# Knot convolutions of a graph network: the corner weights reach the vector engine through PSUM

**Profile.** The page is one execution under the profiler, slowest core; times in us unless marked ns, Lnnn a source line. Parts: engine busy times, 40 slices in busy tenths (PEclk is TensorE's granted clock), DMA queues, the critical chain, the costliest instruction groups (busy, mean ns, idle before and its releaser), DMA issues. The chain is left out here.

```text
span 13607.5 us, 113519 instructions
## 1 busy us (share of the span) xinstructions
PE 4979.0 (37%) x28365; PEld 4353.7 (32%) x28365; DVE 3540.6 (26%) x4329; ACT 1585.4 (12%) x3647; POOL 9720.2 (71%) x9976
## 2 busy tenths in 40 slices
PE   2222223211112211111811111275555567555555
PEld 1111112111112111111411111265555566555554
DVE  3332223111112211111511111243333332333334
ACT  0000001100001000000400000150000024000001
POOL 7777777777777777777277777647777764777776
PEclk5555555555555555555755555587878778777776
DMA  3222222222222222222422222387777767777775
GB/s 80 60 60 60 60 60 53 64 64 65 65 65 60 61 65 65 64 65 64 164 64 65 65 64 65 86 288 212 216 214 212 213 214 272 211 215 213 214 213 134
DMA packets 1033857, 1639.01 MB, mean 120 GB/s; under 512 B 274097, under 2 KB 736595, under 8 KB 1033715
## 3 DMA queue, kind: packets, MB, share of 16 engines
q0 software_dynamic: 418944, 941.80, 29.1%
q1 hardware_dynamic: 611553, 692.60, 15.2%
q10 hardware_dynamic: 3218, 3.20, 0.1%
HBM read 1106.06 MB, written 530.65 MB: 120 GB/s over the span
## 5 line engine op out<-in xcount | busy, mean ns | idle before, releaser
L443 POOL DMA_INDIRECT arena<-knot_table,idx_now x3126 | 3057.5, 978 | 1179.8 <-issue 1092.9
L1152 DVE TENSOR_TENSOR_SCAN scanned<-keep,scanned,PS 128x512 f32<-128x512 bf16 x1170 | 1493.3, 1276 | 6623.0 <-PE PS L819 6582.8
L819 PE MATMUL PS<-ident,plain_rows 128*128 128x128 f32 x3136 | 851.6, 427 | 6432.6 <-DMA plain_rows<-in_x_dram,idx_now 1615.0
L825 PE MATMUL PS<-ident,arena 128*128 128x128 f32 x12544 | 2121.7, 348 | 1809.4 <-DVE arena L1135 1809.4
L819 PEld LDWEIGHTS PS<-ident,plain_rows 128*128 128x128 f32 x3136 | 560.3, 217 | 6722.6 <-issue 6722.5
L825 PEld LDWEIGHTS PS<-ident,arena 128*128 128x128 f32 x12544 | 2058.4, 261 | 1872.8 <-issue 1872.7
L443 POOL DMA_INDIRECT plain_rows<-in_x_dram,idx_now x1563 | 1635.2, 1046 | 526.3 <-issue 445.2
L443 POOL DMA_INDIRECT plain_rows<-rel_table,idx_now x1563 | 1477.5, 945 | 686.8 <-issue 649.0
L443 POOL DMA_INDIRECT plain_rows<-h_table,idx_now x1563 | 1494.0, 956 | 512.9 <-issue 460.5
L443 POOL DMA_INDIRECT plain_rows<-x_table,idx_now x1563 | 1476.3, 945 | 517.1 <-issue 456.6
L1135 DVE TENSOR_TENSOR arena<-arena,basis 128x512 f32<-128x512 f32 x1568 | 994.9, 695 | 2669.1 <-DMA arena<-knot_table,idx_now 2669.1
(11 more groups left out here) (139 smaller groups left out, 2165.7 us busy)
## 6 DMA issues: line engine op xcount, KB each, us to landing
scanned_rows<-turned_rows SPq DMA_DIRECT2D x1176, 256.0 KB
knot_table<-arena SPq DMA_DIRECT2D x196, 800.0 KB, 3.6
keep<-keep_sum SPq DMA_DIRECT2D x1568, 64.0 KB, 2.7
rel_table<-arena SPq DMA_DIRECT2D x98, 512.0 KB, 3.6
keep<-keep_max SPq DMA_DIRECT2D x784, 64.0 KB, 4.8
arena<-knot_table,idx_now POOLq DMA_INDIRECT x3126
plain_rows<-in_x_dram,idx_now POOLq DMA_INDIRECT x1563
plain_rows<-h_table,idx_now POOLq DMA_INDIRECT x1563
```

The costliest lines, as they stand in the source:

```text
L443: pool.indirect_dma_start(into[:, t * width:(t + 1) * width], None, tables[c], bass.IndirectOffsetOnAxis(ap=idx_now[:, k, h, j:j + 1].bitc ...
L819: last = nc.tensor.transpose(turn_ps[k][:, j * P:(j + 1) * P], v[:, j, :], ident[:, :])
L825: last = nc.tensor.matmul(turn_ps[k][:, j * P:(j + 1) * P], v[:, j, s, :], ident[:, :], start=(s == 0), stop=(s == CORNERS - 1))
L1152: V.tensor_tensor_scan(scanned[:, k, :], keep[:, k, :], turn_ps[k], init, *ops).then_inc(s_scanned[k], 1)
```

**Timings so far.**

| what | value |
|---|---|
| time, median of 3 runs | 13634.05 us (13619.8 to 13635.74) |
| the profiled execution: its own time | 13609.23 us |
| its span in the trace | 13607.5 us |
| GpSimd busy | 9720.2 us (71%) |
| TensorE matmul busy | 4979.0 us (37%) |
| VectorE busy | 3540.6 us (26%) |
| ScalarE busy | 1585.4 us (12%) |
| the multiplies of `weigh`, L1135 | 1568, first at 9076.5 us, last at 13449.0 us |

**Reference program.**

```
xk = jnp.einsum('ni,kio->nko', x, W)          # 25 rows of 64 for each node
v = pseudo * (K - 1); bot = jnp.floor(v); frac = v - bot
for s0 in (0, 1):
    for s1 in (0, 1):
        b0 = frac[:, 0] if s0 else 1.0 - frac[:, 0]
        b1 = frac[:, 1] if s1 else 1.0 - frac[:, 1]
        idx = jnp.clip(bot[:, 0] + s0, 0, K - 1) + K * jnp.clip(bot[:, 1] + s1, 0, K - 1)
        msg = msg + (b0 * b1)[:, None] * xk[src, idx]
agg = jax.ops.segment_max(msg, dst, num_segments=N)
out = agg + x @ root + bias
```

**Modification.** ScalarE gets a new step, `stage_weights`, which copies the 8 x 4 corner weights of a group (32 floats per partition) from `basis` in SBUF to one of two PSUM tiles, `weight_ps[k]`. `weigh` takes its weights from there; the gathered rows that it reads and the weighted rows that it writes stay in SBUF. A new pair of semaphores orders the copy and the multiplies. The copy for pair i + 1 stands on ScalarE behind the copy of the turned rows, and it waits for the multiplies of pair i with the same k.

```diff
+        weight_ps = [PS[:, 4 + k, 0:BOX * CORNERS] for k in range(2)]
...
+        s_weights_in_ps = pair("corner_weights_staged")
...
+            def stage_weights(c, i, k):
+
+                n = max_use(c, i)
+                wait_for(act, s_weighted[k], n)
+                act.nop(nofuse=True)
+                nc.scalar.copy(weight_ps[k].rearrange("p (b s) -> p b s", s=CORNERS),
+                               basis[:, bass.ds(2 * i + k, 1), :, :].rearrange("p g b s -> p (g b) s")
+                               ).then_inc(s_weights_in_ps[k], 1)
...
                     if not (isinstance(i, int) and (i, k) == (0, 0)):
                         take_back(*before(i, k))
+                    if MODE[c] == MAX and not (isinstance(i, int) and i == GP - 1):
+                        stage_weights(c, i + 1, k)
...
+                if MODE[c] == MAX:
+                    for h in range(PARTS):
+                        act.wait_ge(s_tabc[h], NT * (TABLE_OF[c] + 1))
+                    for k in range(2):
+                        stage_weights(c, 0, k)
                 pairs(act, edge_step, c, GP, SETUP_PAIRS if c == 1 else 0)
...
                     dve.wait_ge(s_rows_in[c // 3][k], rows_with(c, i, k))
+                    dve.wait_ge(s_weights_in_ps[k], max_use(c, i) + 1)
                     wait_for(dve, s_turned[k], n)
-                    w = basis[:, bass.ds(2 * i + k, 1), :, :].rearrange("p g (h j) s -> p h (g j) s", h=2)
+                    w = weight_ps[k].rearrange("p (h j s) -> p h j s", h=2, s=CORNERS)
```

**Effect.** Change in run time: -0.88%.

The changed kernel took 13513.75 us (median of 4 runs, 13502.12 to 13514.47), against 13634.45 us for the kernel before in the same comparison. The ratio is 0.9912, with a 95% interval of 0.9895 to 0.9929, so between about 97 and 143 us were saved. The forecast was 13470 us with a range of 13440 to 13560. In a later comparison on one chip the kernel before took 13619.95 us (19 runs), so its own level moves by some 15 us from one set of runs to the next.

The account below looks back on a forecast made before the run. The prediction took GpSimd's gathers to bound the knot convolutions: 13634 us less about 165 us (0.43 us for each of 2 x 196 groups), with perhaps 1 us of added cost, gives about 13470 us, range 13440 to 13560.

Parts of the forecast that it names:

- GpSimd sets the pace, VectorE and ScalarE have slack: Knot convolutions: GpSimd's gathers set the pace; VectorE idles 6.66 us before each group's multiplies, so a ScalarE copy costs nothing itself.
- The stretch comes from reading both operands from SBUF: Gathers under the multiplies last 1.33 us instead of 0.95 because VectorE reads both operands from SBUF, which the change ends.
- 0.43 us less for each group, about 165 us: Knot gathers speed up from 1.305 to 1.25 us each, saving 0.43 us for each of 2 x 196 groups.
- The one gather that the prediction timed: Gather under the multiplies in convolution 4: 1.33 us instead of 0.95, its successor 1.64 us later.
- The strongest case against: VectorE's SBUF traffic still blocks GpSimd; longer PSUM-reading multiplies stretch a second gather by 0.2 us: about 13710 us; slower 0.05.
- The argument brought against it: The scan, reading one operand from PSUM, covers a gather of 0.95 us without stretching it.

**Why the prediction was right, and which term was too large.**

**The main cause.** The kernel became faster because VectorE's multiplies no longer hold up GpSimd's gathers. GpSimd's gather instructions set the pace of the knot convolutions, at 1.25 us each. Before, 266 of the 3126 knot gathers started while a multiply with both inputs in SBUF ran, and were held until it was nearly over, 0.37 us each, about 99 us in all. After the change no gather is held by a multiply, and GpSimd's busy time in these gathers fell by 98.1 us (978 to 947 ns each). The stretch from the first to the last knot gather fell by 100.5 us, from 4381.6 to 4281.1 us.

**"GpSimd sets the pace, VectorE and ScalarE have slack": right.** VectorE's multiplies became only 14 ns shorter (681 ns each, 695 ns before; 23 us in all, less than a quarter of the gain, on an engine that sat idle for 2590.8 us ahead of them), ScalarE got 392 copies of 0.20 us more, and the time fell by more than 97 us all the same. Joining the four multiplies of a group to two with the weights in SBUF (the same reads and sizes, another order of the products) shows it from the other side: VectorE's multiplies took 66 us less, and the kernel 220 us more, because each held GpSimd for longer.

**"The stretch comes from reading both operands from SBUF": right, and shown.** With the same copy on ScalarE made into SBUF instead of PSUM, the kernel took 13631.51 us, 1.0008 times the kernel before (0.9999 to 1.0018), with gathers of 981 ns. With the weights in PSUM even multiplies of double length stretched no gather (948 ns on average, 13523.65 us). The gather takes its row numbers from SBUF, which no run here varies. The Trainium skill, page "SBUF — State Buffer", section "Who interferes with whom", says that a VectorE instruction with two SBUF inputs contends with a GpSimd instruction that reads SBUF, since its second input comes through the read interface that the two share. By that rule the input has to leave SBUF, not merely `basis`; the trace agrees, with 981 ns for the copy in SBUF and 947 ns for the copy in PSUM. That a multiply's hold lasts for one instruction is shown too: the waiting gather is let go 0.30, 0.57 and 1.10 us after the start of a multiply of 256, 512 and 1024 elements, 0.12 us before that multiply's recorded end.

**"0.43 us less for each group, about 165 us": the term that was too large.** The sum took the mean pace of a gather, 1.305 us, less the pace of an undisturbed one, 1.25 us, and gave the whole difference to the multiplies. Only about half of it was theirs. Means over busy and idle time show it: the gathers' excess was 978 - 945 = 33 ns, and the idle time's was 330 - 300 = 30 ns. The second part comes for the most part from pauses of about 3 us, 26 of them among the knot gathers of both kernels, which the change did not touch (79 us in all after the change, 82 us before). The arithmetic was also a little off: 1.305 - 1.25 over eight gathers and 392 groups is 172 us, not 165. The mean pace fell to 1.274 us, not to 1.25. The multiplies' part alone, 33 ns x 3126 = 103 us, would have given 13634 - 103 = 13531 us; 13513.75 us was measured. The one gather that the prediction timed lasted 1.33 us instead of 0.95, and 0.38 us for its group went well with 0.43; but 126 of the 392 groups have no stretched gather, and the mean over all groups is 0.25 us. That the measured time still lay inside the range is not because the size was right: 121 us were gained of the 165, and the range was wide enough on that side.

**The strongest case against: no sign of it.** It had VectorE's reads and writes of the gathered and weighted rows block GpSimd as before, and multiplies that read PSUM last longer. With one input in PSUM the reads and writes don't block it, at either length of the multiply, and the multiplies took 681 ns instead of 695. The argument brought against it, that a scan with one input in PSUM lets a gather start beneath it unstretched, pointed the right way; in the rows that gather outlasts the scan by 0.28 us, so it was under it for its larger part only.

**What stays open.** What the 3 us pauses are: the profile puts them down to GpSimd's own issue, they come after every 112th recorded gather in all six traces, and no run here changes them. By medians the gain was 121 us against the 100.5 us in the knot stage of the traces; the interval (97 to 143 us) holds both, and against the 19 later runs of the kernel before it would be 106 us. In the trace 8.4 us of the difference were gained before the first knot gather, where the kernels do the same work. The profiled execution of the changed kernel ran its first 2200 us at a granted clock of 1.00 instead of 0.50 there, but that this is the reason isn't shown.

**What to carry to other kernels.**

Where GpSimd's instructions set the pace, look at the lengths of one form of them, not only at their sum: rows of 0.95 us with some of 1.3 to 1.5 us among them, each under a VectorE instruction with both inputs in SBUF, are the sign. Look at what else VectorE runs there too: a cast with its one input in SBUF also held gathers here. Move the smaller of the two inputs to PSUM with an engine that has time (0.20 us on ScalarE here); shortening the VectorE instructions helps little, as more gathers then meet one (15 us here), and joining them does harm (220 us). Before pricing a stretch, split the mean into busy and idle parts and give the cause only the part in which its mark is seen.

**What the runs showed of the hardware that was not expected.**

Under the multiplies with both inputs in SBUF, the hold lasts until 0.12 us before the recorded end of the one that was running, whatever its length: 0.417 - 0.30, 0.69 - 0.57 and 1.225 - 1.10 us for 256, 512 and 1024 elements. At the opening of the first knot convolution three gathers are held under other instructions of VectorE, in the changed kernel as before:

```profile
9054.06 0.99 DVE L1289 CAST w_parts<-H 64x1600 bf16<-64x1600 f32 x1 [37.49 <-DMA H<-in_L_gnn_W_dram]
9054.25 1.92 POOL L445 DMA_INDIRECT arena<-knot_table,idx_now  x1 [0.30 <-issue]
9055.06 0.99 DVE L1290 CAST w_parts<-H 128x1600 bf16<-128x1600 f32 x1
9056.09 1.82 DVE L1291 TENSOR_TENSOR H<-H,w_parts 128x1600 f32<-128x1600 f32 x1
9056.48 2.58 POOL L445 DMA_INDIRECT arena<-knot_table,idx_now  x1 [0.30 <-issue]
9057.95 0.99 DVE L1292 CAST w_parts<-H 128x1600 bf16<-128x1600 f32 x1
9058.97 1.82 DVE L1293 TENSOR_TENSOR w_parts<-H,w_parts 64x1600 bf16<-64x1600 f32 x1
9059.36 2.25 POOL L445 DMA_INDIRECT arena<-knot_table,idx_now  x1 [0.30 <-issue]
```

The last gather starts 0.39 us into a subtraction with both inputs in SBUF and is stretched by 2.25 - 0.945 = 1.31 us, and 0.39 + 1.31 = 1.70 us is again 0.12 us less than 1.82 us. The other two don't follow that rule. A cast has one input, here in SBUF, and yet the first gather lasts 1.92 us under nothing but two casts; the second one lasts 2.58 us, beyond the end of the subtraction that it started under. Both end 0.12 us after the recorded end of the cast that runs last over them (9056.17 against 9056.05, 9059.06 against 9058.94). So a single input in SBUF doesn't make every VectorE instruction harmless to a gather, and a gather can be held by two instructions in a row. Which property of the cast holds it, no run here separates.

How soon after the multiply the gather starts decides who waits. In the kernel before, a gather that started up to 0.045 us after the first multiply of its group was not held, and from 0.046 us on it was. Here one that started 0.02 us after it was not held, and one that started 0.06 us after it was:

```profile
9097.46 2.59 DVE L1135 TENSOR_TENSOR arena<-arena,basis 128x512 f32<-128x512 f32 x4 [6.87 <-DMA arena<-knot_table,idx_now]
9097.48 0.94 POOL L443 DMA_INDIRECT arena<-knot_table,idx_now  x1 [0.30 <-issue]
...
9107.42 2.54 DVE L1135 TENSOR_TENSOR arena<-arena,basis 128x512 f32<-128x512 f32 x4 [6.17 <-DMA arena<-knot_table,idx_now]
...
9107.48 1.45 POOL L443 DMA_INDIRECT arena<-knot_table,idx_now  x1 [0.30 <-issue]
```

In the first pair the multiplies together took 0.05 us longer instead. A single multiply of the kernel before never took more than 0.77 us (median 0.69), so VectorE lost at most 0.08 us to a gather, while a gather lost up to 0.52 us to a multiply.
